# A third tile of image 1 averaged by TensorE instead of VectorE, in the last stage of a convolution and scan kernel

## Chip, cores and metric

The kernel runs on one core of one Trainium2 chip. The metric is device time in microseconds; a run's time is that of one execution. TensorE is written PE, VectorE DVE, ScalarE ACT, GpSimd POOL.

## What is computed

The reference is two layers over x of 4 images, 32 by 32 pixels, 192 channels, in float32. Layer 0 normalises, projects, convolves and runs four state-space scans; the change does not touch it. Layer 1 is where the change lies (cut):

```python
proj = einsum('bhwd,dc->bhwc', group_norm(x), W_in) + b_in      # 192 -> 384 channels
local = conv3x3_depthwise(proj)                                 # per channel
lr, rl = ema_scan(local, W), reversed ema_scan(local, W)        # s = 0.6 s + 0.4 x, along a row
tb, bt = ema_scan(local, H), reversed ema_scan(local, H)        # the same along a column
mixed = 0.25 * (lr + rl + tb + bt) + local
normed = layer_norm_over_channels(mixed) * ln_g + ln_b
x = x + einsum('bhwc,cd->bhwd', normed, W_out) + b_out
```

## The kernel before, in words

Channels lie on partitions: the 384 inner channels are three tiles of 128 (numbers 0, 1 and TEN = 2), and one tile of one image is 128 x 1024 elements. The last stage, `gate_mix_and_project`, has one hand-written program for each engine; the order of the calls in it is the order of the work, and engines wait for each other by counting semaphores. The change and the prediction speak of these steps, for image i, tile c:

- `project_local` (L1362, PE) projects into one of two PSUM buffers of `ring`, for one half of an image; `pad_half` (L1112, ACT) copies it into the padded tile. The list RING gives every use of those buffers a place: `l210` is image 2, tile 1, half 0; `p1200` would be image 1, tile 2, axis 0 (rows; 1 is columns), bank 0. A use waits until the use two places ahead of it has been read.
- `convolve` on PE (L1377) does the third tile: nine matmuls for each half of an image into the two banks `conv_ps`. Tiles 0 and 1 are convolved by DVE, nine taps each (L1611; the first tap is ACT's).
- `finish_conv` (L1137 and L1138, ACT) copies a convolved half into `y` and, with rows and columns exchanged, into `turned` (a part of `u` in the rows). `exchange` (L1145) does the latter for DVE's tiles.
- The two-way average is done in one of two ways. **By DVE** (the table ON_DVE): for each axis `ema_forward` and `ema_backward` (L1617, scans over the tile), `ema_ends` (L1651) once for all tiles of an image, then `mix_rows` (L1664) and `mix_columns` (L1671) add the two axes to `y`. **By PE** (ON_PE): `turn_to_pixels` (L1405) transposes the tile in pieces of 128 x 128 into `ring`, four for each bank, `copy_by_pixel` (L1155, ACT) copies them to SBUF, `mix_along` (L1419) multiplies eight pieces by a fixed 128 x 128 matrix into `conv_ps`, once for rows, and, after ACT's `copy_along_w` (L1160) has taken them out, once for columns; `add_along_h` (L1677, DVE) adds the columns' share to `y`.
- `mean` (L1290, PE), `centre` (L1558, DVE), `squares` (L1053, ACT), `sum_squares` (L1013 and L1015, POOL), `variance` (L1303, PE), `reciprocal_std` (L1063 and L1065, ACT), `project_final` (L1321, PE) and `residual_final` (L1684 and L1688, DVE) are the layer norm over channels and the last projection, for each half image; 8 and 9 are the halves of image 0. `mean(9)` waits until `centre(8)` has run, since both means lie in one buffer.

Before the change PE averages tiles TEN and 0 of image 2 and all of image 3; DVE averages all of images 0 and 1, and tile 1 of image 2. So `conv_ps` holds nothing but the convolution between the convolutions of images 1 and 2, and the second may begin as soon as ACT has copied the first: in `convolve`,

```python
after(pe, conv_read, 4 * i if half else 4 * i - 2 if i else 0)
```

## Time and profile before

| | |
|---|---|
| median of 3 runs | 690.67 us (689.55 to 691.62) |
| the profiled execution's own time | 691.73 us |
| its span, first to last instruction | 689.8 us |
| PE busy | 551.1 us (80%) |
| DVE busy | 553.7 us (80%) |
| ACT busy | 333.6 us (48%) |
| POOL busy | 176.4 us (26%) |
| mean granted PE clock | 0.858 of full |

The rows come from one profiled execution, with times in microseconds from the start of its span. Stretches of the table are to be read one by one: an engine's share of the whole span says little, since the stages have different limits. A row's "idle before" names the work that ended the engine's pause.

### The profile page before, as it was taken

The page shows a single profiled execution, that of the slowest core. Times are in us where ns is not written, and L with a number is a line of the kernel's source. Part 1 is how long each engine was busy: PE and PEld are TensorE (multiplying, and loading weights), DVE is VectorE, ACT ScalarE, POOL GpSimd, SP SyncE. Part 2 cuts the span into 40 slices and gives each one's busy share as a digit, 9 for nine tenths or more (in the row PEclk, how much of TensorE's full clock was granted, in tenths as well). Part 3 has the DMA queues.
Part 4 walks back from the last instruction along what each step waited for, and adds up shares of the span by engine and source line. Part 5 has one row for each costly group of instructions (what it writes and reads, how often), then busy time and mean ns, then how long its engine had stood idle before and what let it go on. Part 6 is the DMA issues. An engine that isn't in the chain of part 4 may idle for free.

```text
span 689.8 us, 5369 instructions
## 1 busy us (share of the span) xinstructions
PE 551.1 (80%) x1448; PEld 262.6 (38%) x1448; DVE 553.7 (80%) x579; ACT 333.6 (48%) x477; POOL 176.4 (26%) x126
## 2 busy tenths in 40 slices
PE   0899999357578995660899799999789889787796
PEld 0344444133244442330344244443334445354542
DVE  2499999609688887996569779999999999989663
ACT  1543655345875660755375586433422731433350
POOL 3100000101287872211467310000023402222410
PEclk9999999855565667555899999999699999989899
DMA  9200000000000000000700000000000001000103
GB/s 228 55 0 1 0 0 0 0 1 0 0 0 0 1 0 3 0 0 0 182 0 0 1 0 1 0 0 0 1 0 0 1 0 47 0 0 1 46 1 92
DMA packets 3008, 11.46 MB, mean 17 GB/s; under 512 B 252, under 2 KB 264, under 8 KB 2888
## 3 DMA queue, kind: packets, MB, share of 16 engines
q1 hardware_dynamic: 2704, 9.44, 5.3%
q10 hardware_dynamic: 280, 1.73, 0.9%
q8 instruction: 12, 0.20, 0.1%
q14 instruction: 12, 0.10, 0.1%
HBM read 8.02 MB, written 3.15 MB: 16 GB/s over the span
## 4 chain that ended last, share of the span: by engine, by line
PE 35%; DVE 12%; issue 2%; ACT 2%; DVEq 0%; ACTq 0%
PE t_out_ps L1321 9%; PE t_ring L1312 6%; PE t_conv_ps L1377 6%; PE t_ring L1362 5%; DVE y L1611 5%; DVE t_ema_h L1617 2%; PE t_conv_ps L1419 2%; PE t_conv_ps L1284 1%; PE t_var_ps L1303 1%; DVE t_ema_w L1617 1%; PE t_mean_ps L1290 1%; PE t_conv_ps L1342 1%; PE t_out_ps L1299 1%; PE t_ring L1299 1%; DVE y L1677 1%
## 5 line engine op out<-in xcount | busy, mean ns | idle before, releaser
L1611 DVE SCALAR_TENSOR_TENSOR y<-t_pad,inner_params,y 128x1024 f32<-128x1024 f32 x64 | 91.7, 1436 | 1.8
L1321 PE MATMUL t_out_ps<-y,inner_params 128*96 128x512 f32 x180 | 81.9, 605 | 2.2 <-DVE u L1688 2.2
L251 DVE SCALAR_TENSOR_TENSOR u<-c_pad,inner_params,u 128x1024 f32<-128x1024 f32 (+1 forms) x64 | 82.0, 1281 | 2.0
L1005 POOL TENSOR_TENSOR t_sum_y<-y 128x512 f32<-128x512 f32 x12 | 23.5, 1962 | 167.1 <-DVE y L1671 149.4
L183 PE MATMUL c_conv<-c_pad,c_diag 128*128 128x512 f32 x144 | 63.3, 595 | 0.0
L1377 PE MATMUL t_conv_ps<-t_pad,t_diag 128*128 128x512 f32 x144 | 62.9, 594 | 0.0
L492 POOL TENSOR_TENSOR ssm_drive<-ssm_drive,ssm_dtu 128x960 f32<-128x960 f32 x15 | 55.8, 3723 | 26.7 <-DVE ssm_drive L818 26.7
L1312 PE MATMUL t_ring<-xz,model_params 96*128 96x512 f32 x96 | 46.3, 625 | 17.4 <-PEq L370 16.6
L1362 PE MATMUL t_ring<-t_xn,model_params 96*128 96x512 f32 x96 | 50.1, 666 | 4.8 <-ACT t_xn L1094 2.7
L672 PE MATMUL ssm_ps_y<-ssm_hc,inner_params 128*128 128x320 f32 x90 | 42.8, 633 | 13.7 <-DVE ssm_hc L831 13.4
L703 DVE TENSOR_TENSOR_SCAN ssm_h<-ssm_decay,ssm_drive 128x1008 f32<-128x1008 f32 (+1 forms) x24 | 49.0, 2042 | 1.3 <-POOL ssm_drive L494 1.0
L648 PE MATMUL ssm_ps_b<-ssm_xd,ssm_half_ident 44*128 44x320 f32 (+1 forms) x36 | 22.1, 709 | 34.7 <-ACT ssm_xd L519 22.6
L1321 PEld LDWEIGHTS t_out_ps<-y,inner_params 128*96 128x96 f32 x180 | 29.8, 167 | 49.8 <-issue 49.3
L172 PE MATMUL c_ring<-xn,model_params 96*128 96x512 f32 (+1 forms) x96 | 44.6, 623 | 4.1 <-ACT xn L298 4.1
L1112 ACT ACTIVATE t_pad<-t_ring,inner_params 128x512 f32<-128x512 f32 x24 | 16.4, 689 | 51.7 <-PE t_ring L1362 35.8
L1013 POOL TENSOR_TENSOR t_sum_square<-t_square 128x512 f32<-128x512 f32 x12 | 17.7, 1473 | 92.4 <-ACT t_square L1053 71.9
L1377 PEld LDWEIGHTS t_conv_ps<-t_pad,t_diag 128*128 128x128 f32 x144 | 27.5, 191 | 35.3 <-issue 35.3
L183 PEld LDWEIGHTS c_conv<-c_pad,c_diag 128*128 128x128 f32 x144 | 26.8, 189 | 31.7 <-issue 31.7
L672 PEld LDWEIGHTS ssm_ps_y<-ssm_hc,inner_params 128*128 128x128 f32 x90 | 22.5, 266 | 32.9 <-DVE ssm_hc L831 20.7
L1312 PEld LDWEIGHTS t_ring<-xz,model_params 96*128 96x128 f32 x96 | 18.8, 200 | 41.5 <-issue 39.6
L502 POOL TENSOR_SCALAR y<-u,inner_params 128x1024 f32<-128x1024 f32 x3 | 3.3, 1117 | 113.4 <-SPq L370 113.4
L1102 ACT ACTIVATE t_gate<-t_ring 128x512 f32<-128x512 f32 x24 | 14.3, 599 | 37.1 <-PE t_ring L1312 37.1
(176 smaller groups left out, 1035.5 us busy)
## 6 DMA issues: line engine op xcount, KB each, us to landing
xn<-in_x SPq DMA_DIRECT2D x4, 768.0 KB, 16.4
u<-in_x SPq DMA_DIRECT2D x4, 768.0 KB, 9.9
out<-u SPq DMA_DIRECT2D x3, 768.0 KB, 4.3
model_params<-in_model_params ACTq DMA_DIRECT2D x1, 900.8 KB, 8.8
inner_params<-in_inner_params ACTq DMA_DIRECT2D x1, 769.0 KB, 12.8
out<-u SPq DMA_DIRECT2D x2, 384.0 KB, 3.0
w_dt<-in_w_dt ACTq DMA_DIRECT2D x1, 18.0 KB
```

What stands on the lines that cost most here:

```text
L172: last = pe.matmul(ring[:, place, :], t.w_in0[:, k, c * P:(c + 1) * P], x[:, k, b, cols(half)], start=(k == 0), stop=(k == MT - 1))
L183: last = pe.matmul(conv_ps[:, half, :, :], diag[:, k, :], pad[TEN][:, half * ROWS + i:(half + 1) * ROWS + i, j:j + WW], start=(k == 0), st ...
L251: dve.scalar_tensor_tensor(out, window, t.conv_w0[:, c, k:k + 1], out, ALU.mult, ALU.add).then_inc(taps_done[c], 1)
L492: pool.tensor_tensor(here, here, dtu[:, :, :, inside(part)], ALU.mult).then_inc(driven[1], 1)
L672: last = pe.matmul(ps_y[:, k, :, inside(part)], t.ident, hc(n_in)[:, k, :, :], start=(n == 1), stop=(n == REST), skip_group_check=True)
L703: return dve.tensor_tensor_scan(out, factor, term, 0.0, ALU.mult, ALU.add)
L1005: pool.tensor_tensor(here, line(b, half, 0), line(b, half, 1), ALU.add).then_inc(sum_y_done, 1)
L1312: last = pe.matmul(ring[:, item % 2, :], t.w_in0[:, k, DI + c * P:DI + (c + 1) * P], xz[:, k, cols(half)], start=(k == 0), stop=(k == MT - 1))
L1321: last = pe.matmul(place[:, m, :], w[:, k, m * MP:(m + 1) * MP], part(b, half, k), start=(k == 0), stop=(k == CT - 1))
L1362: last = pe.matmul(ring[:, item % 2, :], t.w_in1[:, k, c * P:(c + 1) * P], xn[:, k, cols(half)], start=(k == 0), stop=(k == MT - 1))
L1377: last = pe.matmul(conv_ps[:, half, :, :], diag[:, k, :], pad[TEN][:, half * ROWS + di:(half + 1) * ROWS + di, dj:dj + WW], start=(k == 0) ...
L1611: dve.scalar_tensor_tensor(here, window, t.conv_w1[:, c, k:k + 1], here, ALU.mult, ALU.add).then_inc(taps_done[c], 1)
```

## The change

TEN of image 1 leaves ON_DVE and enters ON_PE. On DVE its two forward and two backward scans, its `mix_rows` and its `mix_columns` are taken out, and `add_along_h(1, TEN)` comes in ahead of `centre(8)`. On PE its turns and both `mix_along` stand between the convolutions of images 1 and 2, with the projection `l211` and `mean(8)` ahead of them; the matrix products need `conv_ps`, so `convolve` of image 2 now waits for `mixed_columns[TEN]` to be 2, which is `add_along_h(1, TEN)`. On ACT the four copies by pixel and the copy along the rows come in between the two halves of the pad of tile 1. POOL's and the DMA queues' programs are the same.

```diff
--- before.py
+++ after.py
@@ -888,12 +888,12 @@
     ROWS = HH // 2
     LAST = NB - 1
     BLOCKS = PX // P
-    ON_DVE = {0: ORDER, 1: ORDER, 2: (1,), LAST: ()}
-    ON_PE = ((2, TEN), (2, 0), (LAST, TEN), (LAST, 0), (LAST, 1))
+    ON_DVE = {0: ORDER, 1: (0, 1), 2: (1,), LAST: ()}
+    ON_PE = ((1, TEN), (2, TEN), (2, 0), (LAST, TEN), (LAST, 0), (LAST, 1))
     MIX_X = (1 + GAIN / 2) / (GAIN / 4 * (1 - DECAY ** 2))
     RING = ("z000 z001 z002 z010 z011 z012 z100 z101 z102 z110 z111 z112 z200 l000 l001 l020 l021 l010 l011 "
             "z201 z202 z210 z211 z212 z300 z301 z302 z310 z311 z312 l100 l101 l120 l121 l110 l111 "
-            "l200 l201 l220 l221 l210 l211 p2200 p2201 p2210 p2211 l300 l301 p2000 p2001 p2010 p2011 "
+            "l200 l201 l220 l221 l210 p1200 p1201 p1210 p1211 l211 p2200 p2201 p2210 p2211 l300 l301 p2000 p2001 p2010 p2011 "
             "l320 l321 l310 l311 p3200 p3201 p3210 p3211 p3000 p3001 p3010 p3011 p3100 p3101 p3110 p3111").split()
     with ExitStack() as ctx:
         sem = lambda what: ctx.enter_context(nc.semaphore(f"t_{what}"))
@@ -1230,7 +1230,11 @@
             finish_conv(1, 0)
             finish_conv(1, 1)
             pad_tile(2, TEN)
-            pad_tile(2, 1)
+            pad_half(2, 1, 0)
+            copy_by_pixel(1, TEN, 0, 1)
+            copy_along_w(1, TEN)
+            pad_half(2, 1, 1)
+            first_tap(2, 1)
             squares(8)
             normalise_for_local(3)
             finish_conv(2, 0)
@@ -1371,6 +1375,8 @@
                         pe.wait_ge(diags, len(TAPS))
                 if i == LAST:
                     pe.wait_ge(mixed_columns[0], LAST)
+                elif i == 2:
+                    pe.wait_ge(mixed_columns[TEN], 2)
                 else:
                     after(pe, conv_read, 4 * i if half else 4 * i - 2 if i else 0)
                 for k, (di, dj) in enumerate(TAPS):
@@ -1485,9 +1491,14 @@
             convolve(1, 0)
             convolve(1, 1)
             project_local(2, 1, 0)
+            turn_to_pixels(1, TEN, 0, 0, 1)
+            turn_to_pixels(1, TEN, 1, 0)
+            mix_along(1, TEN, 0)
+            turn_to_pixels(1, TEN, 1, 1)
+            project_local(2, 1, 1)
+            mix_along(1, TEN, 1)
+            mean(8)
             convolve(2, 0)
-            mean(8)
-            project_local(2, 1, 1)
             convolve(2, 1)
             mean(9)
             project_final(0, 0)
@@ -1760,24 +1771,22 @@
             mix_rows(0, 1)
             mix_columns(0, 1)
             convolve(2, 0, 1, 2)
-            ema_forward(1, 0, TEN, 0, 1)
+            ema_forward(1, 0, 0, 1)
             ema_ends(1, 0)
-            ema_backward(1, 0, TEN)
+            add_along_h(1, TEN)
             centre(8)
-            ema_forward(1, 1, TEN, 0)
+            ema_forward(1, 1, 0)
             convolve(2, 0, 3, 5)
             centre(9)
             convolve(2, 0, 6, 8)
             convolve(2, 1, 1, 1)
             ema_backward(1, 0, 0, 1)
-            mix_rows(1, TEN, 0)
+            mix_rows(1, 0)
             residual_final(8)
             mix_rows(1, 1)
             add_along_h(2, TEN)
             ema_forward(1, 1, 1)
             ema_ends(1, 1)
-            ema_backward(1, 1, TEN)
-            mix_columns(1, TEN)
             residual_final(9)
             ema_backward(1, 1, 0)
             mix_columns(1, 0)
```

PE's order between the convolution of image 1 and the mean of half 9, in the kernel before. `t_ring<-t_xn` is `project_local`, `t_conv_ps<-t_pad` the convolution, two `x9` for the two halves of image 2:

```order
L1377 MATMUL t_conv_ps<-t_pad,t_diag 128x512 x18
L1362 MATMUL t_ring<-t_xn,model_params 128x512 x2
L1377 MATMUL t_conv_ps<-t_pad,t_diag 128x512 x9
L1290 MATMUL t_mean_ps<-t_sum_y,avg_inner 128x512
L1362 MATMUL t_ring<-t_xn,model_params 128x512 x2
L1377 MATMUL t_conv_ps<-t_pad,t_diag 128x512 x9
L1290 MATMUL t_mean_ps<-t_sum_y,avg_inner 128x512
```

The same place in the changed kernel, whose line numbers are a few higher (L1411 is `turn_to_pixels`, L1425 `mix_along`):

```order
L1383 MATMUL t_conv_ps<-t_pad,t_diag 128x512 x18
L1366 MATMUL t_ring<-t_xn,model_params 128x512 x2
L1411 MATMUL t_ring<-inner_params,y 128x128 x8
L1411 MATMUL t_ring<-inner_params,u 128x128 x4
L1425 MATMUL t_conv_ps<-t_kernels,t_gate 128x128 x8
L1411 MATMUL t_ring<-inner_params,u 128x128 x4
L1366 MATMUL t_ring<-t_xn,model_params 128x512 x2
L1425 MATMUL t_conv_ps<-t_kernels,t_gate 128x128 x8
L1294 MATMUL t_mean_ps<-t_sum_y,avg_inner 128x512
L1383 MATMUL t_conv_ps<-t_pad,t_diag 128x512 x18
L1294 MATMUL t_mean_ps<-t_sum_y,avg_inner 128x512
```

Both halves of the convolution of image 2 now stand together, behind all of the averaging and behind the first mean, and the second mean stands behind both.

DVE's order around `centre(8)` in the kernel before (`t_ema_w` and `t_ema_h` are the scans along rows and columns; `t_mean_ps` marks a `centre`):

```order
L1611 SCALAR_TENSOR_TENSOR y<-t_pad0,inner_params,y 128x1024 x2
L1617 SCALAR_TENSOR_TENSOR t_ema_w<-u,y 128x1024 x3
L1651 TENSOR_SCALAR t_ema_w<-t_ema_w 128x96
L1617 SCALAR_TENSOR_TENSOR t_ema_w<-u,t_ema_w 128x1024
L1558 TENSOR_TENSOR y<-y,t_mean_ps 128x3x512
L1617 SCALAR_TENSOR_TENSOR t_ema_h<-u 128x1024 x2
L1611 SCALAR_TENSOR_TENSOR y<-t_pad0,inner_params,y 128x1024 x3
```

and in the changed kernel:

```order
L1622 SCALAR_TENSOR_TENSOR y<-t_pad0,inner_params,y 128x1024 x2
L1628 SCALAR_TENSOR_TENSOR t_ema_w<-u,y 128x1024 x2
L1662 TENSOR_SCALAR t_ema_w<-t_ema_w 128x64
L1688 TENSOR_TENSOR y<-t_conv_ps,y 128x1024
L1569 TENSOR_TENSOR y<-y,t_mean_ps 128x3x512
L1628 SCALAR_TENSOR_TENSOR t_ema_h<-u 128x1024
L1622 SCALAR_TENSOR_TENSOR y<-t_pad0,inner_params,y 128x1024 x3
```

One scan and the backward scan are gone ahead of `centre`, one scan behind it, and the sum of the columns' share stands directly ahead of it.

## Rows read from the trace of the kernel before

**Rows 1.** The page: busy time by engine, and the chain that ended last by engine.

```profile
PE 551.1 (80%) x1448; PEld 262.6 (38%) x1448; DVE 553.7 (80%) x579; ACT 333.6 (48%) x477; POOL 176.4 (26%) x126
...
PE 35%; DVE 12%; issue 2%; ACT 2%; DVEq 0%; ACTq 0%
```

**Rows 2.** Busy time by stretch: length; busy PE, weight load, DVE, ACT, POOL; clock; DMA.

```profile
510.00:600.00 90.00, 79.63 (x246) 40.06 (x244) 86.55 (x52) 33.78 (x43) 28.02 (x12) 0.96 0.03 9
```

**Rows 3.** DVE in order of time: start, us, line, tiles, count, [idle before].

```profile
516.48 9.41 DVE L1617 TENSOR_TENSOR_SCAN t_ema_w<-u,y 128x1024 f32<-128x1024 f32 x3 [0.28 <-ACT u L1138]
...
529.39 1.75 DVE L1558 TENSOR_TENSOR y<-y,t_mean_ps 128x1536 f32<-128x1536 f32 x1 [0.88 <-PE t_mean_ps L1290]
...
541.13 1.75 DVE L1558 TENSOR_TENSOR y<-y,t_mean_ps 128x1536 f32<-128x1536 f32 x1
...
554.34 2.33 DVE L1664 SCALAR_TENSOR_TENSOR y<-y,t_ema_w 128x1024 f32<-128x1024 f32 x2
...
560.30 1.21 DVE L1677 TENSOR_TENSOR y<-t_conv_ps,y 128x1024 f32<-128x1024 f32 x1
...
564.05 2.29 DVE L1617 TENSOR_TENSOR_SCAN t_ema_h<-u,t_ema_h 128x1024 f32<-128x1024 f32 x1
566.44 1.90 DVE L1671 TENSOR_TENSOR y<-y,t_ema_h 128x1024 f32<-128x1024 f32 x1
568.27 1.22 DVE L1684 TENSOR_TENSOR t_out_ps<-t_out_ps,t_rstd 96x1024 f32<-96x1024 f32 x1
...
576.34 1.23 DVE L1677 TENSOR_TENSOR y<-t_conv_ps,y 128x1024 f32<-128x1024 f32 x1 [1.14 <-PE t_conv_ps L1419]
```

**Rows 4.** The chain of waits: start, us, what it lies on.

```profile
539.96 1.17 issue
```

**Rows 5.** PE in order of time, the same columns; two records for each matmul.

```profile
517.05 3.44 PE L1362 MATMUL t_ring<-t_xn,model_params 96*128 96x512 f32 x4 [2.19 <-ACT t_pad L1112]
...
538.57 1.02 PE L1290 MATMUL t_mean_ps<-t_sum_y,avg_inner 128*128 128x512 f32 x2
...
547.34 1.95 PE L1419 MATMUL t_conv_ps<-t_kernels,t_gate 128*128 128x128 f32 x16
549.12 0.60 PE L1405 MATMUL t_ring<-inner_params,u 128*128 128x128 f32 x4
552.32 1.12 PE L1303 MATMUL t_var_ps<-t_sum_square,avg_inner 128*128 128x512 f32 x2 [2.60 <-POOL t_sum_square L1015]
553.29 3.60 PE L1362 MATMUL t_ring<-t_xn,model_params 96*128 96x512 f32 x8
556.72 1.95 PE L1419 MATMUL t_conv_ps<-t_kernels,t_gate 128*128 128x128 f32 x16
559.40 5.36 PE L1321 MATMUL t_out_ps<-y,inner_params 128*96 128x512 f32 x12 [0.73 <-DVE u L1688]
...
568.49 3.65 PE L1419 MATMUL t_conv_ps<-t_kernels,t_gate 128*128 128x128 f32 x16 [1.81 <-DVE y L1671]
...
579.57 15.62 PE L1377 MATMUL t_conv_ps<-t_pad,t_diag 128*128 128x512 f32 x36
```

**Rows 6.** ACT in order of time, the same stretch.

```profile
520.52 0.69 ACT L1112 ACTIVATE t_pad<-t_ring,inner_params 128x512 f32<-128x512 f32 x1 [3.05 <-PE t_ring L1362]
...
549.76 0.60 ACT L1155 ACTIVATE t_gate<-t_ring 128x512 f32<-128x512 f32 x1 [0.54 <-PE t_ring L1405]
...
551.50 1.01 ACT L1160 ACTIVATE y<-t_conv_ps 128x1024 f32<-128x1024 f32 x1
```

**Rows 7.** POOL in order of time.

```profile
549.13 3.14 POOL L1015 TENSOR_TENSOR t_sum_square<-t_sum_square,t_square 128x512 f32<-128x512 f32 x1
...
651.50 1.27 POOL L1013 TENSOR_TENSOR t_sum_square<-t_square 128x512 f32<-128x512 f32 x1 [4.18 <-ACT t_square L1053]
```

**Rows 8.** Two short stretches: their length, busy PE (records), granted clock, DMA share, GB per s.

```profile
518.00:520.00 2.00, 2.00 (x3) 0.50 0.00 0
...
634.00:636.00 2.00, 2.00 (x20) 1.00 0.00 0
```

## The prediction

> **What bounds the kernel now.** The page first: PE and DVE are busy for 551.1 and 553.7 of 689.8 us, and the chain that ended last lies on PE for 35% of the span and on DVE for 12% [rows 1]. By these shares, work taken from DVE and given to PE could be worth little or much, so the next view is busy time by stretch. From 510 to 600 us, where the change lies, DVE works 86.55 of 90 us and PE 79.63 [rows 2]. So DVE is the bound here, but PE is close behind, and the question is what each waits for. DVE in order of time [rows 3] shows it: ahead of centre(8) at 529.39 a pause of 0.88 for a mean, ahead of add_along_h(2, 0) at 576.34 one of 1.14 for PE, and little else. The chain of waits has one more, 1.17 us just ahead of centre(9) at 541.13 [rows 4]. PE in order of time [rows 5] has its convolution of image 2 from 520.5 on, right behind a projection, free of any wait for DVE. That freedom is what the change gives up.
>
> **What leaves DVE.** One of the three forward scans in 9.41 us, 3.14; three scans of some 2.29; a mix_rows, half of 2.33; a mix_columns, 1.90 [rows 3]. That is 3.14 + 6.87 + 1.17 + 1.90 = 13.1 us. What comes: an add_along_h, 1.21. Net 11.9 us, and the 0.28 us for ACT's copy ahead of the scans goes too, as the scans of tiles 0 and 1 don't need it. The fewer elements of ema_ends I cost at nothing; they lie ahead of a wait. If nothing waited, the kernel would gain some 12 us. It does wait, twice.
>
> **First wait, at add_along_h(1, TEN).** DVE now starts its two scans at 516.2 and takes two thirds of 9.41, 6.3, plus 0.3 for ema_ends: it is there at 522.8. PE's side is one chain, since `ring` has two buffers: l210 ends at 517.05 + 3.44 = 520.5 [rows 5]; ACT copies it, 0.69 [rows 6], only then can p1201 be turned, 0.60 [rows 5]; ACT copies that, 0.60 [rows 6]; mix_along of the rows, 1.95; p1211, 0.60; l211, half of 3.60, which also hides ACT's 0.60 + 1.01; mix_along of the columns, 1.95 [rows 5, 6]. 520.5 + 0.69 + 0.60 + 0.60 + 1.95 + 0.60 + 1.80 + 1.95 = 528.7. DVE waits 5.9 us; add_along_h ends at 529.9 and centre(8) starts there, against 529.39: mean(8) comes 1.02 behind the product and lies beside add_along_h. So at this point DVE has won nothing; it is 0.5 us late.
>
> **Second wait, at centre(9).** PE may start image 2's convolution when add_along_h has read `conv_ps`, at 529.9. Eighteen matmuls took 15.62 us [rows 5], so it ends at 545.5, and mean(9) stands behind it, 1.02: 546.5 against 538.57 + 1.02 = 539.6. PE is 6.9 us late. From centre(8) to centre(9) DVE had 11.74 us with a wait of 1.17; less one scan of 2.29, it is there at 529.9 + 11.74 - 1.17 - 2.29 = 538.2 and waits 8.3 us. Centre(9) starts at 546.5 against 541.13 [rows 3]: 5.4 us late.
>
> **What is given back.** From centre(9) to add_along_h(2, TEN) DVE took 19.17 us, now 1.17 less, which is 564.5. But PE's columns' product ended at 556.72 + 1.95 = 558.7 [rows 5], and its stretch from mean(9) on moves as a whole by 6.9, its pause of 2.60 for POOL's sum included, because that sum waits for the variance ahead of it, which PE gives as late. So add_along_h(2, TEN) starts at 565.6 against 560.30: 5.3 late. Next, DVE skips a scan and the mix_columns, 4.2, and would reach residual_final(9) at 569.4; it needs project_final(0, 1), which takes 5.36 [rows 5] behind that product: 571.0 against 568.27, 2.7 late. For add_along_h(2, 0) PE needs another 566.68 - 564.76 = 1.92 us to its first product (the row at 568.49 less its pause of 1.81, and the end of the row at 559.40). From there to add_along_h(2, 0) it took 7.85 us with a product of 3.65, at half clock behind that pause; the pause is gone, so I take 1.95, and 6.15 in all. That gives 579.1 against 576.34; DVE alone would be there at 577.9. So 2.7 us late, and from here on I see no spare time on DVE, and PE's convolution of image 3 [rows 5] moves along with it. DMA and POOL instructions are neither added nor moved.
>
> **Sum: + 2.7 us** on the profiled execution's 691.73 us (span 689.8), which is 1.06 above the median. Against the median of 690.67 it gives 693.4. About 0.3%, 2.1 us, is what a measurement of this kernel can tell from no change.
>
> **Bounds of what no row shows.** The trace has no pixel averaging directly behind a PE pause. The projection l210 runs at 0.50 of the clock [rows 8], 1.2 GHz, behind a pause of 2.19. I take full clock, 2.4 GHz, from 520.5 on: before, from there to mean(9) at 538.57 lie 18.07 us, which is no more than the convolution, a mean and l211 take at full clock, 15.62 + 1.02 + 1.80 [rows 5]. A stretch of nothing but such products and transposes had 1.00 too, the one from 634 to 636 [rows 8]. With a product of 3.65 in place of 1.95, as at 568.49, each product would cost 1.7 more.
>
> The Trainium skill speaks against this (TensorE: Matmul & The Clock Gate, Part 4: PE-mode transpose): transposes are said not to count as PE work for the clock. The row at 634 doesn't bear that out for a short stretch. By that rule the time would be that of the fourth rival.
>
> **Rivals.** *(1) Not slower: POOL catches up.* Half of sum_squares(9) took 3.14 us beside DVE's scans, and 1.27 elsewhere [rows 7]. If DVE's work lies otherwise against it, PE's pause of 2.60 shrinks by 1.9: add_along_h(2, TEN) then starts when DVE is there, 564.5, the projection ends at 569.1, and the loss is 0.8, 691.5. One stretch at half clock less later on, as at 568.49, would make it 689.7. It decides at the variance(9) row: PE must wait there under 1 us. Against it: DVE's two backward scans, which slowed POOL, follow the late centre(9) as before.
>
> *(2) The clock falls in PE's pause ahead of variance(9).* Before, that pause of 2.60 was granted full clock, while one of 1.81 at 568 was not. If it falls, 3.65 us of half clock cost 1.8, 695.2; if the whole of 3.60 for project_local(3, 0) doubles, 3.6, 697.0. No row says which.
>
> *(3) Faster: the waits are short.* If add_along_h(1, TEN) were ready when DVE arrives, and centre(9) too, the 11.9 + 0.28 + 0.88 = 13.1 us would be won, 677.6. To be faster at all, the two waits of 5.9 and 8.3 must lose over 3 us. The order of the calls is against it: mean(9) can't run before both halves of the convolution.
>
> *(4) The averaging runs at 1.2 GHz* up to and into the convolution: two products at + 1.7, l211 at 3.44 for 1.80, + 1.6, and 1.8 in the convolution, 6.8 in all, all of it on the chain: + 9.5, 700.2.
>
> **Chances.** The forecast 0.46 (its own range 692.3 to 694.8), rival 1 0.20, rival 2 0.20, rival 3 0.06, rival 4 0.08. The range from 689.6 to 696.8 leaves out rivals 3 and 4 and the end of rival 2. Slower by over 0.3%: rivals 2 and 4 and two thirds of the forecast, 0.58. Within: rival 1 and most of the rest of the forecast, 0.33. Faster: rival 3 and a rest of rival 1, 0.09.
>
> **What would show it.** DVE idle ahead of L1688 for about 6 us near 523 (right step 1), idle ahead of L1569 for about 8 us near 538 (step 2), and centre(9) at about 546.5. PE's 18 matmuls of the convolution in one piece from 529.9. Later a wait of about 1 us ahead of add_along_h(2, TEN). The prediction is wrong if either large wait is under 4 us, or if the lateness of 5.4 us at centre(9) isn't down to about 2.7 at add_along_h(2, 0), or if DVE has it back by 600 us.

## The result, and the profile after

| | before | after |
|---|---|---|
| median of 20 runs each | 690.83 us | 695.9 us |
| lowest and highest | 686.57 and 695.53 us | 690.15 and 699.88 us |
| the profiled execution's own time | 691.73 us | 695.75 us |
| its span | 689.8 us | 693.7 us |

The ratio of after to before is 1.0066, with a 95% interval of 1.0043 to 1.0089: by it the changed kernel is slower by 4.6 us, 3.0 to 6.2; the two medians differ by 5.07. The forecast was 693.4, in a range from 689.6 to 696.8.

The page of after, engines and shares of the chain that ended last; they answer to [rows 1]:

```profile
PE 551.0 (79%) x1496; PEld 264.2 (38%) x1496; DVE 545.1 (79%) x574; ACT 337.1 (49%) x482; POOL 176.6 (25%) x126
...
PE 40%; DVE 8%; ACT 2%; issue 2%; POOL 1%; DVEq 0%; ACTq 0%
```

DVE is busy 8.6 us less over the whole span, and PE's share of the chain has risen from 35% to 40%, while DVE's fell from 12% to 8%. The busy time by stretch shows the move where the change lies. Columns: length, then busy time and count of PE, PEld, DVE, ACT and POOL, the granted clock, DMA. The first row answers to [rows 2]; the second lies in the new averaging of image 1; the third is the place of the second rival, around PE's pause ahead of variance(9):

```profile
510.00:600.00 90.00, 82.99 (x292) 43.41 (x291) 72.85 (x45) 33.52 (x44) 28.06 (x12) 0.98 0.03 9
522.00:524.00 2.00, 1.87 (x16) 1.50 (x15) 1.97 (x2) 1.55 (x3) 2.00 (x1) 1.00 0.00 0
550.00:562.00 12.00, 8.32 (x43) 5.30 (x42) 11.93 (x8) 6.99 (x10) 5.26 (x2) 1.00 0.00 0
```

DVE is busy for 72.85 us of 90, not 86.55; PE for 82.99, not 79.63. Part of the work has gone, and idle time has taken its place. DVE in order of time shows where (start, length, then the operation; what ended the pause ahead stands in brackets), against [rows 3]:

```profile
513.16 3.49 DVE L1622 SCALAR_TENSOR_TENSOR y<-t_pad,inner_params,y 128x1024 f32<-128x1024 f32 x2
516.58 6.56 DVE L1628 TENSOR_TENSOR_SCAN t_ema_w<-u,y 128x1024 f32<-128x1024 f32 x2
523.17 1.12 DVE L1662 TENSOR_SCALAR t_ema_w<-t_ema_w 128x64 f32<-128x64 f32 x1
529.30 1.23 DVE L1688 TENSOR_TENSOR y<-t_conv_ps,y 128x1024 f32<-128x1024 f32 x1 [5.01 <-PE t_conv_ps L1425]
...
547.32 1.75 DVE L1569 TENSOR_TENSOR y<-y,t_mean_ps 128x1536 f32<-128x1536 f32 x1 [7.27 <-PE t_mean_ps L1294]
...
554.03 5.49 DVE L1628 TENSOR_TENSOR_SCAN t_ema_w<-u,t_ema_w 128x1024 f32<-128x1024 f32 x2
...
567.02 1.22 DVE L1688 TENSOR_TENSOR y<-t_conv_ps,y 128x1024 f32<-128x1024 f32 x1 [1.65 <-PE t_conv_ps L1425]
...
572.24 1.23 DVE L1695 TENSOR_TENSOR t_out_ps<-t_out_ps,t_rstd 96x1024 f32<-96x1024 f32 x1 [1.54 <-PE t_out_ps L1325]
...
580.07 1.22 DVE L1688 TENSOR_TENSOR y<-t_conv_ps,y 128x1024 f32<-128x1024 f32 x1 [0.89 <-PE t_conv_ps L1425]
...
688.91 1.40 DVE L1699 SCALAR_TENSOR_TENSOR u<-t_conv_ps,t_shift,u 96x512 f32<-96x512 f32 x2
```

Five waits for PE, two of them large: 5.01 us ahead of `add_along_h(1, TEN)`, 7.27 ahead of `centre(9)`. The first and the last row of this fence have these counterparts in the trace of before, which is read the same way:

```profile
512.71 3.49 DVE L1611 SCALAR_TENSOR_TENSOR y<-t_pad,inner_params,y 128x1024 f32<-128x1024 f32 x2
...
685.00 1.40 DVE L1688 SCALAR_TENSOR_TENSOR u<-t_conv_ps,t_shift,u 96x512 f32<-96x512 f32 x2
```

So the profiled execution after was 0.45 us late already at image 2's first taps, ahead of anything that the change touches. From these taps to the last addition into the result it took 688.91 - 513.16 = 175.75 us, before 172.29. I call this **the stage**: 3.46 us longer is what the change did in these two executions. In it, DVE is busy for 134.16 us and no longer 144.75, 10.6 less, and idle for 14.0 more. All comparisons of traces below are made by the stage, since the executions differ by some us ahead of it: its first row starts between 507.96 and 516.78 in the traces of these kernels.

PE in order of time, against [rows 5]:

```profile
517.58 3.35 PE L1366 MATMUL t_ring<-t_xn,model_params 96*128 96x512 f32 x4 [2.18 <-ACT t_pad L1112]
520.72 1.65 PE L1411 MATMUL t_ring<-inner_params,y 128*128 128x128 f32 x8
522.50 0.63 PE L1411 MATMUL t_ring<-inner_params,u 128*128 128x128 f32 x4
523.06 2.05 PE L1425 MATMUL t_conv_ps<-t_kernels,t_gate 128*128 128x128 f32 x16
...
530.67 15.69 PE L1383 MATMUL t_conv_ps<-t_pad,t_diag 128*128 128x512 f32 x36 [0.55 <-DVE y L1688]
546.20 1.02 PE L1294 MATMUL t_mean_ps<-t_sum_y,avg_inner 128*128 128x512 f32 x2
...
560.64 1.12 PE L1307 MATMUL t_var_ps<-t_sum_square,avg_inner 128*128 128x512 f32 x2 [3.26 <-POOL t_sum_square L1015]
561.60 3.60 PE L1366 MATMUL t_ring<-t_xn,model_params 96*128 96x512 f32 x8
...
583.31 15.62 PE L1383 MATMUL t_conv_ps<-t_pad,t_diag 128*128 128x512 f32 x36
```

The averaging of image 1 ran at full clock (1.00 from 522 to 530) but for the turns right behind the projection, which began at a granted clock of 0.50. The convolution of image 2 began at 530.67, ten us later than before. POOL's sum, whose end PE awaits at 560.64, against [rows 7]:

```profile
555.24 2.14 POOL L1013 TENSOR_TENSOR t_sum_square<-t_square 128x512 f32<-128x512 f32 x1 [17.58 <-PE t_var_ps L1307]
557.45 3.13 POOL L1015 TENSOR_TENSOR t_sum_square<-t_sum_square,t_square 128x512 f32<-128x512 f32 x1
```

And the chain of waits there (start, length, what), where before it lay on DVE [rows 4]:

```profile
530.67 15.69 PE t_conv_ps L1383 x36
546.36 0.86 PE t_mean_ps L1294 x2
547.22 5.15 PE t_out_ps L1325 x12
...
555.24 2.15 POOL t_sum_square L1013
557.45 3.14 POOL t_sum_square L1015
560.64 1.12 PE t_var_ps L1307 x2
```

From `l210` to `add_along_h(2, 0)` at 580.07 no DVE row stands in this chain but `add_along_h(1, TEN)`. DVE's two large waits aren't themselves the price, by this reading: what counts is that PE is late. The experiments test that.

### The profile page after: what moved, and what is told of

It reads as the page before. It is cut to its first block, busy times and chain, and to the rows that moved or that the text cites. A ratio compares the mean times of both kernels' runs of the same rounds, so it can differ in the third digit from the quotient of the medians.

```text
span 693.7 us, 5470 instructions
## 1 busy us (share of the span) xinstructions
PE 551.0 (79%) x1496; PEld 264.2 (38%) x1496; DVE 545.1 (79%) x574; ACT 337.1 (49%) x482; POOL 176.6 (25%) x126
## 4 chain that ended last, share of the span: by engine, by line
PE 40%; DVE 8%; ACT 2%; issue 2%; POOL 1%; DVEq 0%; ACTq 0%
PE t_out_ps L1325 11%; PE t_conv_ps L1383 7%; PE t_ring L1316 6%; PE t_ring L1366 6%; DVE y L1622 4%; PE t_conv_ps L1425 2%; PE t_var_ps L1307 2%; PE t_conv_ps L1288 1%; PE t_mean_ps L1294 1%; DVE t_ema_h L1628 1%; PE t_ring L1411 1%; PE t_conv_ps L1346 1%; PE t_out_ps L1303 1%; PE t_ring L1303 1%; DVE y L1688 1%
## 5 line engine op out<-in xcount | busy, mean ns | idle before, releaser
L492 POOL TENSOR_TENSOR ssm_drive<-ssm_drive,ssm_dtu 128x960 f32<-128x960 f32 x15 | 54.0, 3597 | 24.8 <-DVE ssm_drive L818 24.8
L672 PE MATMUL ssm_ps_y<-ssm_hc,inner_params 128*128 128x320 f32 x90 | 41.2, 614 | 17.6 <-DVE ssm_hc L831 17.4
L703 DVE TENSOR_TENSOR_SCAN ssm_h<-ssm_decay,ssm_drive 128x1008 f32<-128x1008 f32 (+1 forms) x24 | 50.9, 2122 | 1.5 <-POOL ssm_drive L494 1.1
L648 PE MATMUL ssm_ps_b<-ssm_xd,ssm_half_ident 44*128 44x320 f32 (+1 forms) x36 | 19.5, 631 | 34.4 <-ACT ssm_xd L519 23.7
L1569 DVE TENSOR_TENSOR y<-y,t_mean_ps 128x1536 f32<-128x1536 f32 x12 | 20.9, 1745 | 17.5 <-PE t_mean_ps L1294 17.5
```

The source lines that it names most:

```text
L492: pool.tensor_tensor(here, here, dtu[:, :, :, inside(part)], ALU.mult).then_inc(driven[1], 1)
L672: last = pe.matmul(ps_y[:, k, :, inside(part)], t.ident, hc(n_in)[:, k, :, :], start=(n == 1), stop=(n == REST), skip_group_check=True)
L703: return dve.tensor_tensor_scan(out, factor, term, 0.0, ALU.mult, ALU.add)
```

## The experiments

The theories. **A**: the loss is PE's lateness, carried from the late convolution to `add_along_h(2, TEN)`, with POOL's sum on the way. **B**: the two waits of DVE are the loss; where they go, the time comes back. **C**: DVE's amount of work sets the time wherever it lies. **D**, taken up later: PE is full, and averaging there costs PE what it saves DVE. Stage lengths, from image 2's first tap to the last addition, and the ratios to before. Each stage length is that of one profiled execution. How far it can be trusted is seen from after and e4, whose stages differ by 0.07 us while their executions took 695.75 and 699.81 us.

| | stage, us | against after | ratio to before, 95% |
|---|---|---|---|
| before | 172.29 | - 3.46 | |
| after | 175.75 | | 1.0066, 1.0043 to 1.0089 |
| e1, mean(9) between the halves | 172.82 | - 2.93 | 1.0031, 0.9999 to 1.0062 |
| e2, variance(8) early | 173.12 | - 2.63 | 1.0024, 0.9994 to 1.0055 |
| e4, work given back | 175.68 | - 0.07 | 1.0058, 1.0032 to 1.0084 |
| e5, before with a held convolution | 182.73 | + 6.98 | 1.0157, 1.0102 to 1.0211 |
| e6, means ahead | 173.02 | - 2.73 | 1.0012, 0.9984 to 1.0040 |
| e10, waits filled | 171.02 | - 4.73 | 0.9983, 0.9954 to 1.0011 |
| e11, PE relieved | 167.94 | - 7.81 | 0.9943, 0.9916 to 0.9970 |

### Mean(9) between the halves of the convolution

```diff
@@ -1501,4 +1501,4 @@
             convolve(2, 0)
-            convolve(2, 1)
             mean(9)
+            convolve(2, 1)
             project_final(0, 0)
```

> The changed kernel with mean(9) between the two halves of image 2's convolution. Theory A (PE's lateness carries the loss; DVE's second wait only mirrors it): the wait ahead of centre(9), 7.27 us, goes, but DVE then waits for PE and ACT at residual_final(8) and add_along_h(2, TEN); what is won is only that POOL's sum for half 9 no longer runs beside DVE's scans, so that PE's pause ahead of variance(9) falls from 3.26 to under 1 us: 2 to 3 us less than the changed kernel, about 693. Theory B (the two waits on DVE are themselves the loss): some 7 us less, about 688.5.

Measured: 692.78 us, ratio 1.0031 (0.9999 to 1.0062). DVE in order of time:

```profile
540.32 1.75 DVE L1569 TENSOR_TENSOR y<-y,t_mean_ps 128x1536 f32<-128x1536 f32 x1
...
559.62 1.23 DVE L1695 TENSOR_TENSOR t_out_ps<-t_out_ps,t_rstd 96x1024 f32<-96x1024 f32 x1 [7.02 <-ACT t_rstd L1065]
```

PE and POOL in order of time, at the second variance:

```profile
559.07 1.10 PE L1307 MATMUL t_var_ps<-t_sum_square,avg_inner 128*128 128x512 f32 x2 [1.36 <-ACT t_rstd L1063]
```

```profile
555.58 1.28 POOL L1013 TENSOR_TENSOR t_sum_square<-t_square 128x512 f32<-128x512 f32 x1 [17.57 <-PE t_var_ps L1307]
556.93 1.27 POOL L1015 TENSOR_TENSOR t_sum_square<-t_sum_square,t_square 128x512 f32<-128x512 f32 x1
```

The wait of 7.27 us at `centre(9)` is gone, and 19.3 us later DVE waits 7.02 at `residual_final(8)`, where it had not waited. So the wait itself was worth nothing. What shortened the stage by 2.93 begins with POOL: DVE has its backward scans behind it and sits idle while the sum runs, and the two halves take 1.28 and 1.27 us and not 2.14 and 3.13. PE's pause ahead of variance(9) is then 1.36 instead of 3.26, now for ACT. That is 1.90, seen in full at `add_along_h(2, TEN)` and at the convolution of image 3 (68.21 us into the stage, against 70.15). The other 1.0 is won later, between 600 and 655, in some shorter waits of DVE; I did not follow it further.

### Variance(8) earlier

```diff
@@ -1503,2 +1503,3 @@
             mean(9)
+            variance(8)
             project_final(0, 0)
@@ -1506,3 +1507,2 @@
             turn_to_pixels(2, TEN, 1, 0)
-            variance(8)
             mix_along(2, TEN, 0)
```

> The changed kernel with variance(8) directly behind mean(9), ahead of project_final(0, 0); the order of the means and of the convolution is as in the changed kernel. DVE's waits of 5.0 and 7.3 us stay. Theory A: POOL gets its go for half 9 some 6 us earlier, PE's pause of 3.26 us ahead of variance(9) is gone, and the whole rest comes about 3.3 us earlier: about 692.5. Theory B: as both large waits stand, no change, or 1.6 us at most (DVE's wait at add_along_h(2, TEN)): 694 to 696.

Measured: 692.09 us, ratio 1.0024 (0.9994 to 1.0055). DVE in order of time, then PE:

```profile
546.85 1.75 DVE L1569 TENSOR_TENSOR y<-y,t_mean_ps 128x1536 f32<-128x1536 f32 x1 [7.26 <-PE t_mean_ps L1294]
```

```profile
558.29 1.10 PE L1307 MATMUL t_var_ps<-t_sum_square,avg_inner 128*128 128x512 f32 x2 [1.36 <-ACT t_rstd L1063]
```

Both large waits of DVE stay as they were, 4.94 and 7.26, and still the stage is 2.63 shorter, more than the 1.6 that B allowed at most. That is against B and for A, by the stage; the interval of the ratio alone does not tell this kernel from the changed one. POOL's sum waits for variance(8), so issuing that first lets POOL run beside `project_final(0, 0)`, ahead of DVE's scans. The pause doesn't vanish: ACT then takes its turn with the reciprocal of half 8 behind the last copy by pixel, and 1.36 remains.

### DVE's work given back

Four scans on data that is there anyway, two in each wait. They read `u` and write a part of `ema` that nothing reads behind them, so their results aren't used.

```diff
             ema_ends(1, 0)
+            spare_scans(0, 2)
             add_along_h(1, TEN)
@@ -1779,2 +1786,3 @@
             convolve(2, 0, 3, 5)
+            spare_scans(2, 2)
             centre(9)
```

> The changed kernel with four scans of 1024 elements (2.3 us each, 9.1 us in all) added to DVE, whose results nobody reads: two ahead of add_along_h(1, TEN), two ahead of centre(9). Theories A and B: both pairs lie in DVE's waits, 0 to 1 us more than the changed kernel, the waits there down from 5.0 to about 0.5 and from 7.3 to about 2.7. Theory C (DVE's work sets the time of this stretch wherever it lies): about 9 us more, 705.

Measured: 695.14 us, ratio 1.0058 (1.0032 to 1.0084), stage 175.68 against 175.75. What is left of the two waits:

```profile
532.92 1.23 DVE L1689 TENSOR_TENSOR y<-t_conv_ps,y 128x1024 f32<-128x1024 f32 x1 [0.51 <-PE t_conv_ps L1426]
...
550.95 1.75 DVE L1570 TENSOR_TENSOR y<-y,t_mean_ps 128x1536 f32<-128x1536 f32 x1 [2.74 <-PE t_mean_ps L1295]
```

Four scans of 2.28 us, 9.1 in all, cost nothing. C has fallen for this place: of the 13.1 us that the change takes from DVE, 9.1 could have stayed.

### The kernel before, with its convolution held

DVE keeps all its work, and PE's convolution of image 2 waits until `centre(8)` has run; `l211` and mean(8) go ahead of it.

```diff
@@ -1373,2 +1373,5 @@
                     pe.wait_ge(mixed_columns[0], LAST)
+                elif i == 2:
+                    pe.wait_ge(centred, CT * 9)
+                    pe.wait_ge(conv_read, 8)
                 else:
@@ -1487,5 +1490,5 @@
             project_local(2, 1, 0)
-            convolve(2, 0)
-            mean(8)
             project_local(2, 1, 1)
+            mean(8)
+            convolve(2, 0)
             convolve(2, 1)
```

> The kernel before, all of image 1 averaged by DVE, but with the second projection of tile 1 and mean(8) moved ahead of image 2's convolution, both halves of it in one piece, and its start held until centre(8) is done (near 531 us, about where the changed kernel starts it). It prices the held convolution without the work taken from DVE. Theory A: centre(9) some 6 us late as in the changed kernel, and nothing given back behind it: 5 to 7 us more than the kernel before, about 696.5, and so 1 to 3 more than the changed kernel. Theory C: DVE was the bound and PE has room, no change from the kernel before, 690.8.

Measured: 699.93 us, ratio 1.0157 (1.0102 to 1.0211), stage 10.44 longer than before: a miss in size. PE in order of time:

```profile
525.66 17.77 PE L1380 MATMUL t_conv_ps<-t_pad,t_diag 128*128 128x512 f32 x36 [7.04 <-DVE y L1561]
...
557.71 2.08 PE L1303 MATMUL t_var_ps<-t_sum_square,avg_inner 128*128 128x512 f32 x2 [3.28 <-POOL t_sum_square L1015]
559.58 5.80 PE L1362 MATMUL t_ring<-t_xn,model_params 96*128 96x512 f32 x8
```

Lateness of PE alone, with none of the averaging and none of DVE's relief, costs more than the change does. Half of it is the clock, which the theory had left out: PE paused for 7.04 us, and the convolution behind that took 17.77 for 15.69, with a granted clock of 0.51 from 525 to 530; it paused 3.28 for POOL, and the two groups behind that took 2.08 and 5.80 (0.62 from 557 to 566), where they take 1.12 and 3.60 at full clock in the trace after. That is 2.08 + 3.16 = 5.24 us; the other 5.2 is the rest, which I put down to the hold and did not take apart. In the changed kernel PE fills the same stretch with the averaging, and the clock there is 1.00 from 522 to 546.

### Both means ahead of the convolution

PE takes mean(8) right behind `l210` and mean(9) ahead of the convolution; DVE takes `centre(8)` first and `add_along_h(1, TEN)` behind its scan of the columns. The variance of half 8 moves up too, between the halves of the convolution.

```diff
@@ -1493,2 +1493,3 @@
             project_local(2, 1, 0)
+            mean(8)
             turn_to_pixels(1, TEN, 0, 0, 1)
@@ -1499,6 +1500,6 @@
             mix_along(1, TEN, 1)
-            mean(8)
+            mean(9)
             convolve(2, 0)
+            variance(8)
             convolve(2, 1)
-            mean(9)
...
@@ -1773,7 +1773,7 @@
             convolve(2, 0, 1, 2)
+            centre(8)
             ema_forward(1, 0, 0, 1)
             ema_ends(1, 0)
-            add_along_h(1, TEN)
-            centre(8)
             ema_forward(1, 1, 0)
+            add_along_h(1, TEN)
             convolve(2, 0, 3, 5)
```

> The changed kernel with centre(8) ahead of DVE's scans and mean(8) behind l210, mean(9) ahead of image 2's convolution, variance(8) between its halves, and one more scan (columns, tile 0) ahead of add_along_h(1, TEN). DVE then has work in both waits: I expect the wait ahead of add_along_h(1, TEN) at 1 us or less and none ahead of centre(9). Theory A (PE's lateness carries the loss): the convolution starts no earlier than before, near 16 to 18 us behind the first taps of image 2, so DVE's waits move to residual_final(8) and add_along_h(2, TEN), and all that is won is about 3 us, as with the mean or the variance alone: 692.5. Theory B (the two waits on DVE are the loss): 10 us or more, 685 or less.

Measured: 691.17 us, ratio 1.0012 (0.9984 to 1.0040): within what can be told from before. DVE in order of time:

```profile
524.76 1.75 DVE L1569 TENSOR_TENSOR y<-y,t_mean_ps 128x1536 f32<-128x1536 f32 x1 [5.54 <-PE t_mean_ps L1294]
...
562.40 1.23 DVE L1695 TENSOR_TENSOR t_out_ps<-t_out_ps,t_rstd 96x1024 f32<-96x1024 f32 x1 [10.37 <-ACT t_rstd L1065]
```

The waits at `add_along_h(1, TEN)` and `centre(9)` are both gone, and two others stand in their place, 5.54 and 10.37. The first I had not expected: mean(8) stands behind `l210`, and `l210` still runs at half clock behind PE's pause. Waits of DVE in this stretch move about and the time follows PE: 10 us or more, as B had it, was not won.

### The waits filled

The kernel of the last experiment, with seven taps of image 2's tile 1 moved up into its wait of 10.37.

```diff
             mix_rows(1, 0)
+            convolve(2, 1, 2, 8)
             residual_final(8)
...
             mix_columns(1, 1)
-            convolve(2, 1, 2, 8)
             ema_forward(2, 0, 1)
```

> The kernel with the means ahead (e6) and, in addition, the seven taps of image 2's tile 1 that came behind mix_columns(1, 1) moved ahead of residual_final(8), where DVE waited 10.4 us; nothing moved on PE or ACT. Theory A (PE's lateness carries the loss up to the convolution of image 3): the wait there is filled to about 1 us, but add_along_h(2, TEN) and (2, 0) come when PE has them, and the 9 us of taps that are gone behind them show as waits for PE or for its pads of image 3 there: 0 to 3 us less than e6, 688 to 691. Theory B (DVE's work and waits set the time): 8 us or more less, 683 or below.

Measured: 690.34 us, ratio 0.9983 (0.9954 to 1.0011); the stage is 2.0 shorter than in e6. DVE in order of time:

```profile
552.42 10.99 DVE L1622 SCALAR_TENSOR_TENSOR y<-t_pad,inner_params,y 128x1024 f32<-128x1024 f32 x7
563.32 1.22 DVE L1695 TENSOR_TENSOR t_out_ps<-t_out_ps,t_rstd 96x1024 f32<-96x1024 f32 x1
```

The wait is filled to the last, with work that DVE otherwise does some 34 us later. Of 11 us moved into idle time, 2 came back. PE's rows up to the convolution of image 3 stay where they were (68.74 us into the stage, 68.76 in e6), and at 603.25 DVE has waited 7.06 for a mean, where e6 has no wait.

### PE relieved

The kernel e6 again, and DVE's work the same. ACT pads the third tile of image 2 ahead of its last copy of image 1, which shortens the pause of PE ahead of `l210`; `project_final(0, 1)`, 5.3 us that nobody waits for then, goes behind tile 0's averaging.

```diff
             finish_conv(1, 0)
-            finish_conv(1, 1)
             pad_tile(2, TEN)
+            finish_conv(1, 1)
             pad_half(2, 1, 0)
...
             mix_along(2, TEN, 1)
-            project_final(0, 1)
             turn_to_pixels(2, 0, 0, 0, 1)
...
             project_local(3, TEN, 1)
+            project_final(0, 1)
             project_local(3, 1, 0)
...
             ema_ends(1, 1)
-            residual_final(9)
             ema_backward(1, 1, 0)
...
             mix_columns(1, 1)
-            convolve(2, 1, 2, 8)
+            convolve(2, 1, 2, 3)
+            residual_final(9)
+            convolve(2, 1, 4, 8)
```

> The kernel with the means ahead (e6), and PE's path shortened instead: ACT pads image 2's third tile ahead of its last copy of image 1's (PE's pause of 2.2 us ahead of l210 falls to about 1, and with it the half-clock stretch behind it goes), and project_final(0, 1) is moved behind the averaging of tile 0, just ahead of l310, with residual_final(9) behind two of DVE's taps. Theory A: 3 to 7 us less than e6, 684 to 688. Theory B: DVE's work is the same and its waits are only moved, no change from e6, 691.

Measured: 687.32 us, ratio 0.9943 (0.9916 to 0.9970): faster than before, with the stage 5.1 shorter than in e6. PE in order of time, then DVE:

```profile
517.68 1.96 PE L1366 MATMUL t_ring<-t_xn,model_params 96*128 96x512 f32 x4 [0.95 <-ACT t_pad L1112]
```

```profile
558.25 1.23 DVE L1695 TENSOR_TENSOR t_out_ps<-t_out_ps,t_rstd 96x1024 f32<-96x1024 f32 x1 [10.37 <-ACT t_rstd L1065]
```

`l210` behind a pause of 0.95 takes 1.96, not 3.38. DVE's wait of 10.37 is still there to the hundredth, and 5.1 us were won around it. Its other waits up to image 3 shrank as PE came earlier: the one at `centre(8)` from 5.54 to 2.63, and those of 1.54 and 0.89 at `residual_final(9)` and `add_along_h(2, 0)` are gone, 5.3 in all. How the 5.1 us divide between the pad and the moved projection was not tested. Together with e10 this is the clearest pair: filling DVE's largest wait gave 2, leaving it and bringing PE's results earlier gave 5.

### The order fitted anew, for both kernels

Does the averaging on PE pay at all? If PE were full (D), no order would bring the 11.9 us in. Three kernels were made whose calls are those of the change (e7, e9) or of before (e8), in an order fitted by laying out the durations of rows from the traces and permuting the calls of DVE, PE and ACT from image 2's first taps on until the end came earliest. The same fit was used for e7 and e8. The piece of e9 on PE and DVE around the change:

```diff
@@ -1493,23 +1500,27 @@
             project_local(2, 1, 0)
-            turn_to_pixels(1, TEN, 0, 0, 1)
+            turn_to_pixels(1, TEN, 0, 0)
+            turn_to_pixels(1, TEN, 0, 1)
             turn_to_pixels(1, TEN, 1, 0)
-            mix_along(1, TEN, 0)
             turn_to_pixels(1, TEN, 1, 1)
-            project_local(2, 1, 1)
-            mix_along(1, TEN, 1)
+            mix_along(1, TEN, 0)
             mean(8)
+            mix_along(1, TEN, 1)
+            project_local(2, 1, 1)
+            mean(9)
             convolve(2, 0)
             convolve(2, 1)
-            mean(9)
             project_final(0, 0)
...
@@ -1772,39 +1784,64 @@
             mix_columns(0, 1)
-            convolve(2, 0, 1, 2)
+            convolve(2, 0, 1, 1)
+            convolve(2, 0, 2, 2)
+            centre(8)
+            convolve(2, 0, 3, 3)
+            add_along_h(1, TEN)
             ema_forward(1, 0, 0, 1)
             ema_ends(1, 0)
-            add_along_h(1, TEN)
-            centre(8)
             ema_forward(1, 1, 0)
```

The changed kernel:

> The changed kernel, the same instructions, but the order of the calls for images 1 to 3 fitted anew on PE, DVE and ACT: means, variances and centres as early as their inputs allow, ACT's pad of the third tile ahead of its copies of the convolution, DVE's taps of image 2's and 3's tiles spread so that they fill its waits, project_final(0, 1) later on PE. Theory A: DVE's 11.9 us of less work count once neither engine waits for the other: 12 to 20 us less than the changed kernel, 676 to 684. Theory D (PE is full in this stretch, the averaging costs PE what it saves DVE): 693 or above.

The kernel before:

> The kernel before, DVE averaging all of image 1, its calls fitted anew in the same way. It tells how much of the run above is owed to the order alone. Theory A: the order alone is worth 6 to 13 us (678 to 685), and the changed split is 4 to 10 us faster than this when both are fitted. Theory D: this one is as fast as the refitted changed kernel, or faster.

The changed kernel, a second fit:

> A second fitted order of the changed kernel: both row and column turns ahead of the first product, l211 behind the products, DVE's four scans of image 1 behind add_along_h(1, TEN), the scans of image 2 among the taps of image 3. Theory A: 1 to 4 us less than the first fitted order, 673 to 682. Theory D: 693 or above.

| | median, us | ratio to before, 95% |
|---|---|---|
| e8, before in a fitted order | 680.67 | 0.9875, 0.9828 to 0.9922 |
| e7, changed in an order fitted the same way | 675.87 | 0.9801, 0.9755 to 0.9846 |
| e9, changed, second fit | 671.07 | 0.9748, 0.9703 to 0.9792 |

The order alone is worth 1.25%, 8.6 us, without the change. With it the change wins: e7 is 4.8 us under e8 by the medians, and e9 9.6 under e8 and 18.4 under before in the same comparison. The two were not compared directly: their intervals to before overlap a little, but the slowest of six runs of e7, 676.93, is under the fastest of six of e8, 677.56. Neither e8's order nor the others' are claimed to be the best, and e9 had one fit more than e8, so that the change's share of the 18.4 is known by these fits alone: somewhere about 5 to 10, if e8's order is as good as theirs. D as it was put, 693 or above, falls. In e8 the chain of waits lies on DVE from 539 to 600, so that there DVE's work is what counts. The stretches from 510 to 600 of e9 and of e8, columns as above:

```profile
510.00:600.00 90.00, 86.62 (x317) 45.57 (x316) 80.46 (x56) 43.30 (x56) 25.03 (x14) 1.00 0.03 9
```

```profile
510.00:600.00 90.00, 79.45 (x253) 39.59 (x252) 82.85 (x56) 36.35 (x49) 20.50 (x12) 0.96 0.03 9
```

In e9 PE is busy for 86.62 of 90 us at a clock of 1.00 throughout; in after it was 82.99 at 0.98. PE in order of time in e9, at the place of the change:

```profile
513.35 1.96 PE L1373 MATMUL t_ring<-t_xn,model_params 96*128 96x512 f32 x4 [0.95 <-ACT t_pad L1112]
...
521.20 2.02 PE L1432 MATMUL t_conv_ps<-t_kernels,t_gate 128*128 128x128 f32 x16 [0.34 <-ACT y L1160]
...
525.64 15.62 PE L1390 MATMUL t_conv_ps<-t_pad,t_diag 128*128 128x512 f32 x36
```

The convolution of image 2 begins 15.4 us behind the first tap (510.23), 17.5 in after, and PE does not wait there for `add_along_h(1, TEN)`, since that has run beside `l211`. From `l210` to 590 no pause of PE is longer than 0.95. DVE still waits 7.24 us for mean(8) at 520.97, and the chain of waits has no row of DVE there: up to 563 it runs over PE and ACT.

## Why the prediction was right, and what it missed

It said slower by 2.7 us in the profiled execution. It was 3.46 in the stage, and 4.6 (3.0 to 6.2) by the ratio. So the direction and the mechanism were right, and the size was too small. The median of 695.9 lies above the forecast's own 692.3 to 694.8 and inside the stated range only because that was stretched for rival 2; it lies nearest that rival's 695.2, whose mechanism the trace does not show. That part is luck. Step by step, less the 0.45 us that the execution had lost ahead of the change:

| | predicted | measured |
|---|---|---|
| add_along_h(1, TEN) starts | 528.7 | 528.85 |
| centre(8) starts | 529.9 | 529.99 |
| convolution of image 2 starts | 529.9 | 530.22 |
| centre(9) starts | 546.5 | 546.87 |
| add_along_h(2, TEN) starts | 565.6 | 566.57 |
| residual_final(9) starts | 571.0 | 571.79 |
| add_along_h(2, 0) starts | 579.1 | 579.62 |

- **First wait.** The chain of PE was priced to 0.15 us. The wait is 5.01 and not 5.9 because DVE was there later: `ema_ends`, which I put at 0.3, took 1.12 beside POOL. It ends within a wait, so this cost nothing.
- **Second wait.** Predicted 8.3, measured 7.27. Here I misread [rows 4]: I took the 1.17 us of "issue" ahead of `centre(9)` for a pause of DVE and struck it from the way there. The row of DVE in the trace of before covers that time (535.45 + 5.76 = 541.21, against the start of `centre(9)` at 541.13 in [rows 3]), so there was no pause to strike, and DVE, which ends its taps at 540.06, arrives 1.4 us later than I said, 1.17 of it by this:

```profile
535.45 5.76 DVE L1611 SCALAR_TENSOR_TENSOR y<-t_pad,inner_params,y 128x1024 f32<-128x1024 f32 x3
```

  It lies ahead of a wait, so the sum did not feel it. A chain's "issue" is to be held against the engine's own rows before it is called idle. What the sum did lack at this point is 0.15 us in the chain of PE above and 0.2 us between the start of `centre(8)` and the first matmul, which I had set equal.
- **What is given back.** Here lies the term that was mis-sized most: "its pause of 2.60 for POOL's sum included". It was 3.26. The sum's first half took 2.14 and not 1.47. It stands against this row of before:

```profile
547.59 1.47 POOL L1013 TENSOR_TENSOR t_sum_square<-t_square 128x512 f32<-128x512 f32 x1 [8.78 <-PE t_var_ps L1303]
```

  Before, it began 0.24 us ahead of DVE's backward scans (547.83) and the first of these was held, 3.38 us for 2.28; now the scans began at 554.03, 1.21 us ahead of it, the first took 2.28, and POOL was held. The lateness was above my figure by 0.4 us at centre(9), by 1.0 at `add_along_h(2, TEN)`, where the 0.66 of the pause has come in, by 0.5 at `add_along_h(2, 0)` and by 0.76 at the end of the stage.
- **The end.** From `add_along_h(2, 0)` on I forecast no spare time. Less the offset the lateness is 3.3 us there and 3.46 at the last row: nothing was won back.
- **Rival 1**, POOL catches up, needed PE to wait under 1 us at variance(9). It waited 3.26. My ground against it, that the scans still follow the late `centre(9)`, held: they slowed POOL's first half as well.
- **Rival 2**, the clock falls in that pause: it did not, 1.00 from 550 to 562. In e5 it did, behind a pause of 3.28, and cost 3.2 us; my price was 1.8 to 3.6. So the rival was a fair one. Whether it strikes in some executions of the changed kernel, and makes part of their spread, I did not test.
- **Rival 3**, short waits: they were 5.01 and 7.27, and e1 and e6 show that with these waits gone (the second in e1, both in e6) most of the time did not come back. That rival was argued wrongly: it took the waits for the price. Its ground, that mean(9) can't run before both halves of the convolution, holds for the order as written alone; e1 and e6 run it earlier.
- **Rival 4**, averaging at 1.2 GHz: the products took 2.05 and 2.02 us and the granted clock was 1.00 from 522 to 530. Only the first turns, right behind `l210`, were slow, 1.65 for what takes 1.04 further on. I had written that no row of before shows averaging directly behind a pause of PE. That was wrong: the product of 568.49, which I used myself, is one. And in the stretch from 634 to 636 thirteen of the twenty records are of a product, so it said little on transposes. The rule of the Trainium skill (TensorE: Matmul & The Clock Gate, Part 4: PE-mode transpose), that transposes don't count as PE work for the clock, would have given 700.2 here; the trace does not bear it out for transposes mixed with products and a projection.

The two large waits, which the prediction set at the centre, were right as a mark of PE's lateness and no more. It is e2 and e4 that show it: in e2 the stage gets shorter while both stay, in e4 they are filled with 9.1 us of work and it does not move.

The ratio gives more than the stage does (4.6 against 3.46), but the interval reaches down to 3.0, and single executions of either kernel spread over some 9 us. Nothing more can be told from it.

## What to carry to other kernels

When work moves from a busy engine to its neighbour, don't count the work, follow the neighbour's next deadline: here 10.6 us left DVE in the stage, and the loss came from one accumulator that PE had to get back from DVE ahead of a 15.6 us convolution. A wait is only a mark; try what filling it gives and what relieving the engine it waits for gives (2 us against 5 here), before you mend it. And an offload should be judged with the order fitted anew: as placed this one cost 4.6 us, with the calls reordered it was worth some 5 to 10, by the fits made here.

## What the runs showed of the hardware

- **Equal pauses of PE, unequal clocks.** Behind a pause of 3.26 us in after the projection took 3.60, full clock; behind one of 3.28 in e5 it took 5.80. Behind 2.18 `l210` took 3.35, half clock for most of it; behind 0.95 it took 1.96. The length of the pause alone does not tell. Ahead of the pauses of 3.26 and 3.28 PE had done the same work, from the final projection on, at a granted clock of 1.00 from 546 to 554 in both traces. What differs lies further back: in e5 a pause of 7.04 and a slow start of the convolution, some 30 us before. The cause stays open.
- **DVE and POOL take turns.** An `ema_ends` of 64 elements a partition took 1.12 us beside POOL and 0.23 without; beside POOL it ended at 524.29, and POOL's sum at 524.19. Two scans took 6.56 beside POOL, 3.28 each, and 2.28 alone; POOL's sums beside scans took 3.13, and 1.27 alone [rows 7]. One scan and one sum thus take some 3.2 us together and 2.28 + 1.27 = 3.55 one after the other: little is won by laying them side by side. The Trainium skill (SBUF — State Buffer, Who interferes with whom) calls the port pair that the two engines share an exclusive lock, and says that a DVE instruction with two SBUF inputs contends with a GpSimd instruction that reads SBUF. The trace agrees for the scans, which read two tiles in SBUF, with the 3.28 and 3.13 above. Which of the two began first decided who was held, and so the 0.67 us of POOL's first half that the prediction missed.
